# Combining expert results and computing attention scores: from GpSimd, VectorE and ScalarE to VectorE, TensorE and ScalarE

### Which function is being tuned?

```python
y = jnp.einsum('ne,end->nd', cw, oe)          # two chosen experts' results per row, weighted
x = x + (y + z)                               # z: the shared expert
...
# the attention, on the layernorm of that x
in_fts = jnp.einsum('ne,he->nh', inlayer, W1) # W1: 128 x 256
f_1 = in_fts @ w2 + b2[0]
f_2 = in_fts @ w3 + b3[0]
logits = f_1[:, None] + f_2[None, :]
```

### What does the change do?

Both additions go to VectorE: x plus the first result, then plus the second. GpSimd does nothing in the combining. The scores are matrix products on TensorE: each tile of x is turned (two transposes), copied out by ScalarE, and multiplied with the score vectors (two products of 2 columns). VectorE copies all 16 tiles' scores out at the end. The score vectors, and their sum, are computed from W1, w2 and w3 directly after the router's products, by TensorE; VectorE sums W1 before and copies the vectors out behind, both in its stream between the last normalised tile and the small operations on the activation parameters. The five loads for them move from the end of ScalarE's stream to the head of SyncE's.

```diff
         def _(sp):
+            sp.dma_start(att_w1, dram["L1_gnn_W1"]).then_inc(S["att_w_in"], 16)
...
         def _(pool):
-            def both_results(c):
-                pool.wait_ge(y_landed[c], 16 * TOPK)
-                nc.gpsimd.tensor_tensor(y_in[c][:, 0], y_in[c][:, 0], y_in[c][:, 1], ALU.add).then_inc(S["combined_half"], 1)
...
-                nc.gpsimd.tensor_tensor(product[0][:, some], x[:, some], u_wide[:, 0].unsqueeze(1).to_broadcast([P, SOME, D]),
-                                        ALU.mult).then_inc(S["product_ready"], 1)
...
         def _(act):
-            act.dma_start(att_w1, dram["L1_gnn_W1"]).then_inc(S["att_w_in"], 16)
...
-            nc.scalar.activation(u_wide.rearrange("p c d -> p (c d)"), bank[0], ACT.Copy).then_inc(S["u_ready"], 1)
...
-                    for t in range(c * SOME, (c + 1) * SOME):
-                        nc.scalar.activation(product[which][:, t], product[which][:, t], ACT.Identity,
-                                             accum_out=f_raw[:, which, t:t + 1]).then_inc(S["f_raw_ready"], 1)
+            for t in range(NT):
+                xT_out(t % 2, (S["sum_turned"], t + 1), S["sumT_ready"])
...
         def _(pe):
             logits(NT - 1, 1)
 
+            pe.wait_ge(S["w1_added"], 1)
+            for k in range(KD):
+                nc.tensor.matmul(ps_u[:, k], att_w1[:, k * P:(k + 1) * P], att_w23, start=True, stop=True)
+            nc.tensor.matmul(ps_u[:, KD], w1_sum[:, 0:1].to_broadcast([P, P]), att_w23, start=True, stop=True
+                             ).then_inc(S["u_summed"], 1)
...
+            def turn_sum(t):
+                pe.wait_ge(S["combined"], t // SOME + 1)
+                if t >= 2:
+                    pe.wait_ge(S["sumT_ready"], t - 1)
+                turn(t % 2, x[:, t], S["sum_turned"])
+
+            def scores(t):
+                pe.wait_ge(S["sumT_ready"], t + 1)
+                for k in range(KD):
+                    last = nc.tensor.matmul(ps_f[:, t], xT[:, t % 2, k, :], u_col[:, k], start=(k == 0), stop=(k == KD - 1))
+                last.then_inc(S["f_summed"], 1)
+
+            turn_sum(0)
+            for t in range(NT):
+                if t + 1 < NT:
+                    turn_sum(t + 1)
+                scores(t)
...
         def _(dve):
+            dve.wait_ge(S["att_w_in"], 16 * 5)
+            nc.vector.tensor_reduce(w1_sum[:, 0:1], att_w1, AX, ALU.add).then_inc(S["w1_added"], 1)
+            dve.wait_ge(S["u_summed"], 1)
+            nc.vector.tensor_copy(u_col, ps_u[:, 0:KD]).then_inc(S["u_ready"], 1)
+            nc.vector.tensor_copy(u_sum, ps_u[:, KD]).then_inc(S["u_ready"], 1)
             dve.wait_ge(S["small_in"], 16 * SMALL_DMAS)
...
             for c in range(NT // SOME):
-                tiles = range(c * SOME, (c + 1) * SOME)
                 some = slice(c * SOME, (c + 1) * SOME)
-                dve.wait_ge(S["combined_half"], c + 1)
-                nc.vector.tensor_tensor(x[:, some], x[:, some], y_in[c][:, 0], ALU.add).then_inc(S["combined"], 1)
+                dve.wait_ge(y_landed[c], 16 * TOPK)
+                link(nc.vector.tensor_tensor(x[:, some], x[:, some], y_in[c][:, 0], ALU.add))
+                nc.vector.tensor_tensor(x[:, some], x[:, some], y_in[c][:, 1], ALU.add).then_inc(S["combined"], 1)
                 dve.wait_ge(S["combined"], c + 1)
-
-                for t in tiles:
+                for t in range(c * SOME, (c + 1) * SOME):
                     nc.vector.bn_stats(stats[:, t], x[:, t]).then_inc(S["stats_done"], 1)
-                if c == 0:
-                    dve.wait_ge(S["u_ready"], 1)
-                    link(nc.vector.tensor_reduce(u_sum, u_wide, AX, ALU.add))
-                nc.vector.tensor_tensor(product[1][:, some], x[:, some], u_wide[:, 1].unsqueeze(1).to_broadcast([P, SOME, D]),
-                                        ALU.mult).then_inc(S["product2_ready"], 1)
-            dve.wait_ge(S["product2_ready"], NT // SOME)
-            nc.vector.tensor_reduce(f_raw[:, 1, some], product[1][:, some], AX, ALU.add).then_inc(S["f_raw_ready"], 1)
+            dve.wait_ge(S["f_summed"], NT)
+            link(nc.vector.tensor_copy(f_raw.rearrange("p c t -> p t c"), ps_f))
             dve.wait_ge(S["stats_done"], NT)
```

More of the change, by code:

```diff
@@ L557, in mixture @@
     y_in = [after.take(F32, TOPK, SOME, D) for _ in range(NT // SOME)]
-    product = [after.take(F32, NT, D) for _ in range(2)]
-    att_w1, att_w23 = after.take(F32, D), after.take(F32, 2)
-    u_wide = after.take(F32, 2, D)
+    att_w1, att_w23 = small.take(F32, D), small.take(F32, 2)
+    w1_sum, u_col = small.take(F32, 2), small.take(F32, KD, 2)
     f_raw, u_sum, f_bias = mem["f_raw"], mem["u_sum"], mem["f_bias"]
@@ L584, in mixture @@
     ps_tile = bank[6][0:1, 64:64 + NS]
+    ps_u = bank[2][:, 0:2 * (KD + 1)].rearrange("p (k c) -> p k c", c=2)
+    ps_f = bank[2][:, 0:2 * NT].rearrange("p (t c) -> p t c", c=2)
     ps_params = bank[4][:, 0:7 * (NS + 1)].rearrange("p (c s) -> p c s", s=NS + 1)
@@ L590, in mixture @@
              "tables_done", "tables_out", "slots_ready", "sent", "ex_turned", "exT_ready", "h_summed", "swi",
[L591 to L594, removed]
+             "sig_ready", "t_turned", "tT_ready", "y_summed", "z_added", "y_copied", "pick_ready", "combined", "row_kept", "biases_ready", "bias_rounded",
+             "bias_left", "bias_picked", "att_w_in", "w1_added", "u_summed",
+             "u_ready", "sum_turned", "sumT_ready", "f_summed")
     S = {name: sem("b_" + name) for name in names}
@@ L606, in small_load @@
                 sp.dma_start(view, ap).then_inc(S["small_in"], 16)
+            sp.dma_start(att_w1, dram["L1_gnn_W1"]).then_inc(S["att_w_in"], 16)
+            for c, name in enumerate(("L1_gnn_w2", "L1_gnn_w3")):
+                sp.dma_start(att_w23[:, c:c + 1], dram[name].rearrange("(p o) -> p o", o=1),
+                             allow_slow_non_contiguous=True).then_inc(S["att_w_in"], 16)
+            for c, name in enumerate(("L1_gnn_b2", "L1_gnn_b3")):
+                sp.dma_start(f_bias[:, c:c + 1], dram[name].rearrange("(p o) -> p o", o=1).to_broadcast([P, 1]),
+                             allow_slow_non_contiguous=True).then_inc(S["att_w_in"], 16)
             for part in range(PARTS):
@@ L1103, in _ @@
             for c in range(NT // SOME):
-                tiles = range(c * SOME, (c + 1) * SOME)
                 some = slice(c * SOME, (c + 1) * SOME)
-                dve.wait_ge(S["combined_half"], c + 1)
-                nc.vector.tensor_tensor(x[:, some], x[:, some], y_in[c][:, 0], ALU.add).then_inc(S["combined"], 1)
+                dve.wait_ge(y_landed[c], 16 * TOPK)
+                link(nc.vector.tensor_tensor(x[:, some], x[:, some], y_in[c][:, 0], ALU.add))
+                nc.vector.tensor_tensor(x[:, some], x[:, some], y_in[c][:, 1], ALU.add).then_inc(S["combined"], 1)
                 dve.wait_ge(S["combined"], c + 1)
-                for t in tiles:
+                for t in range(c * SOME, (c + 1) * SOME):
                     nc.vector.bn_stats(stats[:, t], x[:, t]).then_inc(S["stats_done"], 1)
-                if c == 0:
-                    dve.wait_ge(S["u_ready"], 1)
-                    link(nc.vector.tensor_reduce(u_sum, u_wide, AX, ALU.add))
-                nc.vector.tensor_tensor(product[1][:, some], x[:, some], u_wide[:, 1].unsqueeze(1).to_broadcast([P, SOME, D]),
-                                        ALU.mult).then_inc(S["product2_ready"], 1)
-            dve.wait_ge(S["product2_ready"], NT // SOME)
-            nc.vector.tensor_reduce(f_raw[:, 1, some], product[1][:, some], AX, ALU.add).then_inc(S["f_raw_ready"], 1)
+            dve.wait_ge(S["f_summed"], NT)
+            link(nc.vector.tensor_copy(f_raw.rearrange("p c t -> p t c"), ps_f))
             dve.wait_ge(S["stats_done"], NT)
-            dve.wait_ge(S["f_raw_ready"], 2 * NT - SOME + 1)
 def run_tiles(engine, step):
```

### What does the profiler show before the change?

One profiled execution on the slowest core, in us unless ns is written; L12 is line 12 of the kernel. 1 busy time (PEld: TensorE's weight loads), 2 busy tenths in 40 slices (PEclk: granted clock), 3 DMA queues, 4 the chain that ended last, 5 costly groups with the idle time before them and its releaser, 6 DMA issues. The chain is left out here.

```text
span 620.1 us, 10341 instructions
## 1 busy us (share of the span) xinstructions
PE 490.9 (79%) x2713; PEld 355.9 (57%) x2714; DVE 441.6 (71%) x940; ACT 303.4 (49%) x587; POOL 140.5 (23%) x240
## 2 busy tenths in 40 slices
PE   2699999979367999999999998101299999999333
PEld 2456667658343666666666665001288888888222
DVE  4988888743554667566666664296788999995797
ACT  2833343417612333444444443055788888886352
POOL 1300000002327550444444444491000000000021
PEclk9899999995557999999999999555689999999756
DMA  8745449208329630222223221712011111100004
GB/s 290 321 136 178 161 144 382 86 2 247 102 63 346 212 119 26 77 85 86 87 85 92 85 85 60 250 38 85 34 69 69 68 68 68 68 34 0 0 0 135
DMA packets 37109, 70.40 MB, mean 114 GB/s; under 512 B 4347, under 2 KB 29698, under 8 KB 34274
## 3 DMA queue, kind: packets, MB, share of 16 engines
q1 hardware_dynamic: 31226, 58.59, 28.1%
q0 software_dynamic: 3792, 10.39, 4.7%
q10 hardware_dynamic: 2072, 1.20, 0.6%
HBM read 40.86 MB, written 18.83 MB: 96 GB/s over the span
## 5 line engine op out<-in xcount | busy, mean ns | idle before, releaser
L917 PE MATMUL PSUM<-ARENA,SMALL 128*128 (+1 forms) x252 | 95.0, 501 | 0.0
L821 ACT ACTIVATE SMALL<-SMALL 128x192 f32<-128x192 f32 x63 | 28.7, 456 | 106.1 <-DVE SMALL L1086 106.1
L1086 DVE TENSOR_SCALAR SMALL<-PSUM,SMALL 128x192 f32<-128x192 f32 x63 | 30.1, 477 | 66.3 <-PE PSUM L918 66.3
L939 PE MATMUL PSUM<-ARENA,SMALL 97*128 (+1 forms) x252 | 72.4, 410 | 1.4 <-ACT SMALL L804 1.4
L744 POOL DMA_INDIRECT token_y<-SMALL x47 | 46.2, 982 | 97.7 <-ACT SMALL L811 97.7
L348 PE MATMUL PSUM<-ARENA 128*128 128x512 f16 x256 | 59.9, 388 | 6.1 <-DVE ARENA L468 6.1
L1324 PE MATMUL PSUM<-XLN,ARENA 128*128 128x256 f32 x256 | 61.1, 382 | 0.0
L917 PEld LDWEIGHTS PSUM<-ARENA,SMALL 128*128 128x128 f32 x252 | 44.3, 196 | 17.8 <-issue 1.5
L939 PEld LDWEIGHTS PSUM<-ARENA,SMALL 97*128 97x128 f32 x252 | 43.4, 192 | 16.1 <-issue 12.6
L1324 PEld LDWEIGHTS PSUM<-XLN,ARENA 128*128 128x128 f32 x256 | 46.5, 192 | 5.3 <-issue 0.2
L1311 PE MATMUL PSUM<-CONST,ARENA 128*128 128x128 f32 x256 | 36.9, 280 | 12.4 <-ACT ARENA L1245 12.4
(11 more groups left out here) (259 smaller groups left out, 1094.2 us busy)
## 6 DMA issues: line engine op xcount, KB each, us to landing
ARENA<-adj SPq DMA_DIRECT2D x16, 1024.0 KB, 4.8
ARENA<-EDGES SPq DMA_DIRECT2D x16, 512.0 KB, 2.9
slot_x<-ARENA SPq DMA_DIRECT2D x6, 1032.0 KB, 13.1
ARENA<-L_ffn_expert_w SPq DMA_DIRECT2D x4, 1536.0 KB, 12.6
SMALL<-slot_x SPq DMA_DIRECT2D x47, 129.0 KB, 2.1
ARENA<-token_y SPq DMA_DIRECT2D x8, 512.0 KB, 6.8
ARENA<-L_ffn_expert_w SPq DMA_DIRECT2D x4, 768.0 KB, 14.9
X<-x SPq DMA_DIRECT2D x4, 512.0 KB, 7.6
```

What stands on the lines that cost most here:

```text
L917: nc.tensor.matmul(ps_h[s], xT[:, s, k, :], of_expert(w1, e, k), start=(k == 0), stop=False)
L939: last = nc.tensor.matmul(ps_y[s], tT[0:rows_, s, k, :], of_expert(w2, e, k, rows_), start=(k == 0), stop=(k == KI - 1))
L1086: nc.vector.tensor_scalar(gate[:, s], h[:, :, 0], c(3), c(5), ALU.min, ALU.max).then_inc(S["swi"], 1)
```

### How fast was the old version?

| what | before |
|---|---|
| median of 3 runs | 622.11 us |
| runs | 622.44, 621.41, 622.11 us |
| span of the profiled execution (its own time is recorded only as this span) | 620.1 us |
| TensorE matmul busy | 490.9 us (79%) |
| VectorE busy | 441.6 us (71%) |
| ScalarE busy | 303.4 us (49%) |
| GpSimd busy | 140.5 us (23%) |
| router's loop, first transpose to last product | 140.8 to 160.4 us |
| combining, first result landed to last instruction of the block | 397.0 to 423.2 us |
| first instruction of the attention's block | 428.2 us |

### What was expected?

The prediction took TensorE's half-clock score loop to bound the combining stage: -3.6 us there and +1.1 us at the head of the block sum to -2.5 us, 619.6 us, range 616.5 to 621.8 us.

### What happened to the run time?

New time over old: 0.9845, so faster.

The changed kernel took 612.08 us (median of 4 runs, 611.27 to 614.26) against 622.28 us for the kernel before (4 runs): ratio 0.9845, 95% interval 0.9823 to 0.9867, which is 9.6 us less (1.5%); the two medians differ by 10.2 us. That is outside the forecast range of 616.5 to 621.8 us. The profiled executions span 620.1 and 609.2 us.

What follows compares the result with a forecast made beforehand.

Steps and rivals of the forecast that it cites:

- from the first landed result to the end of the block: Combining stage: 397.0 to 423.2 us before, 26.2 us all on the path; ending at 419.6 saves about 3.6 us.
- TensorE sets the pace at half clock: Combining stage: TensorE is the slower side, 4.7 us a chunk at half clock, like the router's 19.6 us for 16 tiles.
- VectorE's chunk: Combining stage: two additions of 1.23 us and statistics of 1.41 us, with gaps about 4.0 us a chunk.
- VectorE and GpSimd stretch each other: Combining stage before: the two engines lengthen each other's work; the change takes GpSimd, row sums and the second addition's detour away.
- The head of the block gives some back: Router: VectorE waits for the score vectors, so the choice of experts comes about 1.1 us later.
- The six added products behind the router's loop: Behind the router's last product at 160.4: six more passes at 0.22 us end at 161.7.
- the chain of small operations behind them: Router: two copies, two parameter operations and ScalarE's exponential, some 0.2 us each, move the operation at 161.89 to about 163.0.
- The loads and the sum of W1: Head of the block: the early loads and this sum hide behind the router's loop.
- The forecast's way to a slower kernel: Head: late single-word loads or parameter chain through ScalarE's later work lose 5 us, giving 623.5 us; chance of slower 0.10.
- Its way to a larger gain: Combining stage: if TensorE's clock rises in the new loop, VectorE's pace sets the end, saving 4 us more; no chance given.

### Why was the prediction wrong?

The forecast was 619.6 us, a gain of 2.5 us; the kernel took 612.08 us, a gain of 9.6 us by the ratio 0.9845.

**The main cause.** The gain has two causes of about equal size. One was forecast: the combining stage became 4.52 us shorter (26.76 to 22.24 us from the first landed result to its last instruction). The other was not: the gap from there to the attention's first instruction fell from 4.59 to 0.63 us. At the end of a block GpSimd has a finishing step, which the program can leave out; with it, the next block began about 7 us after GpSimd's arrival when GpSimd arrived late. Before, GpSimd's last multiplication ended at 421.4 us, and the next block began at 428.2 us, though all other engines had been done at 423.8. After, GpSimd has nothing to do behind its last store near 388 us, and TensorE's last product ends at 417.8, so the step is hidden. With one wait more on GpSimd until TensorE's last product, and no work, the gap came back (6.98 us from GpSimd's arrival, 6.87 us on VectorE) and the changed kernel took 619.87 us. With the finishing step left out of the kernel before, that kernel took 618.38 in place of 622.32 us; left out of the changed kernel, it gave nothing measurable (612.37 us).

**The step that failed.** The prediction let the path run "from the first landed result to the end of the block" and took what follows as unchanged. It counted only the instructions of the stage. It said that the attention's block waits, and the profile showed that block beginning at 428.2 us, but the 4.6 us between were given no owner: a change of this gap was a term put at nothing without a reason, and it measured 3.96 us. The kernel before held the clue: at the previous boundary, where GpSimd had been idle for 114 us, the gap was 0.53 us.

**TensorE sets the pace at half clock: right.** Forecast was the router's 19.6 us for 16 tiles, at half clock. It took 19.46 us at a granted clock of 0.50 (1.2 GHz), with TensorE busy throughout. VectorE's chunk took 3.82 us against the 4.0 forecast. The stage saved 4.52 us against 3.6; the difference is a misread end of the stage before, 423.2 us (ScalarE's) where VectorE's last reduction ended at 423.8, and a start, a loop and a last copy that were each 0.1 to 0.2 us quicker. With the first addition put back on GpSimd, the stage was 2.42 us longer; so that part of the change carries about half of the stage's saving. No run moved the score products alone; that they carry the rest is not shown.

**VectorE and GpSimd stretch each other: right, but not measured by its lines.** VectorE's addition of one chunk took 3.02 us beside GpSimd's multiplication and 1.23 us alone. The lines that the forecast cited for it hold only the first addition, 1.23 us, which nothing had stretched.

**The head of the block gives some back: the sign right, half the size.** Forecast was a delay of 1.1 us for the router's chain; all four traces with the score vectors beside the router show 24.31 us from the block's first VectorE instruction to the router's first reduction, and both traces without show 23.8 us: 0.5 us. The six added products behind the router's loop took 1.26 us (1.3 forecast). The miss is in the chain of small operations behind them, counted with 0.2 us each in a row. The forecast went from 161.7 to 163.0 us, 1.3 us, though its five terms give only 1.0; the chain took 0.75 us (161.09 to 161.84), because the operations start as little as 0.07 us after one another. The loads and the sum of W1, which ended at 156.96 us, before the router's loop did at 159.80 us, were hidden, as forecast.

**Small terms that were missing.** From the start of GpSimd's last store to the issue of the result loads pass 3.3 us in both traces where the weights for the score vectors are loaded at that moment, and 2.54 us in all four traces where they are loaded at the start of the block. That the loads hold up the store is argued from this; no run moved them alone. In the attention's first stretch VectorE reached its first long pass 0.66 us sooner, and TensorE's 32 products there took 5.71 us in place of 6.37. In the four traces where TensorE had been idle for 4 to 10 us before them they took 5.5 to 6.0 us at a mean granted clock of 0.61 to 0.68, and in the two where it had been idle for over 33 us they took 6.4 to 6.5 us at 0.57 to 0.58. No run isolates this.

**The rivals named beforehand.** The forecast's way to a slower kernel, late loads or a parameter chain behind ScalarE's later work, did not come about. Its way to a larger gain, a rise of TensorE's clock in the new loop, did not either. It had named 4 us more, and the gap gave 3.96 us more; that the two sizes agree is chance.

### What carries over to other kernels?

An engine's last instruction isn't its end: at a meeting of all engines ask when each arrives, GpSimd above all, and compare the gap with that at a boundary where GpSimd had long been idle. In this kernel, GpSimd's work at the tail of a block held the next block back until about 7 us after it ended; the part of that which other engines didn't cover was lost, 3.84 us here. GpSimd's additions brought no gap when they ended 13 us before TensorE's last product; that 7 us would do is an estimate from the length of the wait. Where a new loop has the form of one that the kernel already runs, take its period from there, clock included: 19.6 us against 19.46 here.

### What did the runs show of the hardware?

- From GpSimd's late arrival at the end of a block to the next block passed about 7 us: 6.8 us behind a multiplication, 6.98 us behind a bare wait some 29 us after its last instruction, so recent arithmetic isn't needed for it. With the finishing step left out, the 6.8 us fell to 2.94 us, and VectorE was then the last to end. Of what the step consists no run shows, and no run joined the bare wait with the step left out.
- A float32 addition of 128x1024 on VectorE took 1.23 us alone and up to 3.36 us beside GpSimd's additions.
- TensorE, busy without a break for some 19 us with transposes and narrow products in float32, stayed at a granted clock of 0.50 (1.2 GHz) all the while. In TensorE's first 32 products of the attention, 5.5 to 6.5 us long, the mean granted clock was 0.57 to 0.68.
